# Half-precision compares in the routing of a mixture of experts, and its multiplies shared between ACT and POOL

**Profile.** The page is one execution under the profiler, slowest core; times in us unless marked ns, Lnnn a source line. Parts: engine busy times, 40 slices in busy tenths (PEclk is TensorE's granted clock), DMA queues, the critical chain, the costliest instruction groups (busy, mean ns, idle before and its releaser), DMA issues.

```text
span 2888.5 us, 39766 instructions
## 1 busy us (share of the span) xinstructions
PE 2444.2 (85%) x9584; PEld 1593.6 (55%) x9584; DVE 1606.2 (56%) x4935; ACT 757.9 (26%) x2284; POOL 1575.2 (55%) x1662
## 2 busy tenths in 40 slices
PE   7999788778766998996898988888887874999994
PEld 3344355444435886444555555544545553888883
DVE  7755565867765324635666766577776764111113
ACT  3599422222312222220111111111110112232331
POOL 1377677777762552004777777577777771222220
PEclk9999899798877999998999999999999896999997
DMA  5311233334444776535556556433334443665665
GB/s 198 132 60 60 83 106 106 102 108 120 120 117 144 230 239 198 196 146 184 181 174 190 172 171 192 140 106 105 106 106 116 124 120 102 208 220 204 205 216 182
DMA packets 210660, 432.24 MB, mean 150 GB/s; under 512 B 39760, under 2 KB 129678, under 8 KB 201006
## 3 DMA queue, kind: packets, MB, share of 16 engines
q1 hardware_dynamic: 131528, 234.19, 24.2%
q0 software_dynamic: 75440, 192.81, 22.7%
q10 hardware_dynamic: 3510, 3.20, 0.3%
HBM read 326.29 MB, written 103.77 MB: 149 GB/s over the span
## 4 chain that ended last, share of the span: by engine, by line
PE 40%; DMA 8%; DVE 7%; issue 3%; POOL 2%; DVEq 1%; ACT 1%; SPq 0%; POOLq 0%; ACTq 0%
PE pb L698 9%; PE pb L990 7%; PE pb L977 7%; DMA Gf<-hx_d,gid 6%; PE pb L731 5%; PE pb L422 4%; PE pb L764 2%; POOL Gf L632 2%; PE pb L770 1%; DVE xc L1106 1%; DVE oh L1076 1%; DMA hst<-y_d 1%; PE pb L815 1%; PE pb L708 1%; PE pb L752 1%
## 5 line engine op out<-in xcount | busy, mean ns | idle before, releaser
L632 POOL DMA_INDIRECT Gf<-hx_d,gid x1245 | 1192.1, 957 | 605.1 <-issue 412.8
L698 PE MATMUL pb<-Gf,oh 128*128 128x256 f32 (+1 forms) x2490 | 790.7, 426 | 241.5 <-DMA Gf<-hx_d,gid 154.0
L698 PEld LDWEIGHTS pb<-Gf,oh 128*128 128x128 f32 x2490 | 451.6, 203 | 532.5 <-issue 230.5
L1106 DVE TENSOR_TENSOR xc<-xc,pb 128x264 f32 (+1 forms) x830 | 349.2, 421 | 292.9 <-PE pb L698 266.7
L1076 DVE TENSOR_SCALAR oh<-iota,dstl,inv 128x128 f32<-128x128 f32 x830 | 300.6, 363 | 0.1
L1024 ACT ACTIVATE moe<-pb,parT 128x256 f32<-128x256 f32 (+1 forms) x384 | 170.0, 447 | 424.7 <-PE pb L977 419.3
L660 POOL DMA_INDIRECT y_d<-moe,desr x112 | 111.9, 999 | 264.9 <-DVE moe L1638 241.2
L1106 DVE TENSOR_TENSOR accb<-accb,pb 128x256 f32 x415 | 173.1, 417 | 136.8 <-PE pb L698 121.5
L654 POOL DMA_INDIRECT moe<-xn_d,tokr x112 | 108.9, 972 | 249.7 <-PE pb L965 150.4
L1859 POOL DMA_INDIRECT rec_d<-accb x154 | 154.8, 1005 | 152.2 <-DVEq L2155 102.9
L731 PE MATMUL pb<-tmpb,xT 128*128 128x512 f32 x400 | 197.5, 619 | 0.5 <-ACT xT L1368 0.5
(11 more groups left out here) (373 smaller groups left out, 3232.5 us busy)
## 6 DMA issues: line engine op xcount, KB each, us to landing
hx_d<-hst SPq DMA_DIRECT2D x74, 1024.0 KB
tmpb<-in_L_ffn_W_dram SPq DMA_DIRECT2D x32, 1024.0 KB, 5.5
accb<-in_L_ffn_W_dram SPq DMA_DIRECT2D x32, 1024.0 KB, 5.9
Gf<-hx_d,gid POOLq DMA_INDIRECT x1245
tmpb<-in_L_ffn_W_dram SPq DMA_DIRECT2D x32, 512.0 KB, 4.1
accb<-in_L_ffn_W_dram SPq DMA_DIRECT2D x32, 512.0 KB, 4.5
moe<-dl_d SPq DMA_DIRECT2D x52, 256.0 KB, 3.7
b2c<-in_L_ffn_b_dram SPq DMA_DIRECT2D x64, 128.0 KB, 5.6
```

The lines of the kernel that those rows point to most:

```text
L632: nc.gpsimd.indirect_dma_start(G[:, q, 0:D], None, hx2_d if n == 2 else hx_d, bass.IndirectOffsetOnAxis(gid[:, c:c + 1], axis=0)).then_inc ...
L698: nc.tensor.matmul(pb[bank[c % len(bank)]][:, 0:width], oh[:, k % OHN, :], G[:, q, 0:width], start=True, stop=True).then_inc(s_sg, 1)
L1106: v.tensor_tensor(at, at, pb[bank[c % len(bank)]][:, 0:width], ALU.add).then_inc(s_acc, 1)
```

**Timings so far.**

| | us |
|---|---|
| median of 3 runs (lowest, highest) | 2894.93 (2891.92, 2896.76) |
| profiled execution | 2890.31 |
| its span | 2888.5 |
| PE busy | 2444.2 (85%) |
| DVE busy | 1606.2 (56%) |
| POOL busy | 1575.2 (55%) |
| ACT busy | 757.9 (26%) |
| mean granted clock of TensorE | 0.93 |

**Computes.**

```python
def moe(x, Wg, W1, b1, W2, b2):
    logits = x @ Wg
    topk_vals, topk_idx = jax.lax.top_k(logits, 2)
    topk_w = jax.nn.softmax(topk_vals, axis=-1)
    combine = (one_hot(topk_idx, 8) * topk_w[..., None]).sum(axis=1)
    h = act(jnp.einsum('td,edh->teh', x, W1) + b1)
    y = jnp.einsum('teh,ehd->ted', h, W2) + b2
    return x + jnp.einsum('ted,te->td', y, combine)

x = x + gnn0(layernorm(x)) + mix0(layernorm(x)); x = x + moe0(layernorm(x))
x = x + gnn1(layernorm(x)) + mix1(layernorm(x)); x = x + moe1(layernorm(x))
```

**Change tried.** The whole numbers to compare (`posuf`, `possf`) and the row of column numbers (`iotah`, a new copy made once) are stored in half precision, in place of single precision; all of them are below 2048 and keep their value. The compares alternate between the first and the second choice for each group of five tiles. ACT multiplies the unit one-hots of the first choice only, and POOL those of the second, five tiles in one instruction. PE takes the groups in the order in which they are made. The accumulations per table keep their order.

```diff
--- before.py
+++ after.py
@@ -217,8 +217,9 @@
         pos = sm[:, 384:384 + 2 * T].rearrange("p (m t) -> p m t", m=2)
         posi, posu, poss = [sm[:, 904 + 2 * T * n:904 + 2 * T * (n + 1)].bitcast(I32).rearrange("p (m t) -> p m t", m=2)
                             for n in range(3)]
-        posuf, possf = [sm[:, 904 + 2 * T * n:904 + 2 * T * (n + 1)].rearrange("p (m t) -> p m t", m=2)
-                        for n in range(3, 5)]
+        posuf, possf = [sm[:, 904 + 2 * T * 3 + T * n:904 + 2 * T * 3 + T * (n + 1)].bitcast(F16)
+                        .rearrange("p (m t) -> p m t", m=2) for n in range(2)]
+        iotah = sb("iotah", [128, 128], F16)
         dA, dN, dS, dV = [sm[:, 904 + UNITS * n:904 + UNITS * (n + 1)] for n in range(4)]
         dG = sm[:, 440:440 + UNITS]
         var = sm[0:P, 356:372]
@@ -341,6 +342,8 @@
         s_cmb = sem("s_cmb")
         s_rt = sem("s_rt")
         s_moh = sem("s_moh")
+        s_meqp = sem("s_meqp")
+        s_mohp = sem("s_mohp")
         s_meq = sem("s_meq")
         s_mph = sem("s_mph")
         s_minv = sem("s_minv")
@@ -660,6 +663,10 @@
                     g.indirect_dma_start(y2_d, bass.IndirectOffsetOnAxis(desr[:, u:u + 1], axis=0), ysb[k % 2][:, a, :], None)\
                         .then_inc(s_ys[k % 2], 16)
 
+            for t in range(0, T, U):
+                pool.wait_ge(s_meqp, TI * n + t // U + 1)
+                g.tensor_tensor(mU[:, 1, t:t + U, :], mU[:, 1, t:t + U, :],
+                                pay[:, t:t + U].unsqueeze(2).to_broadcast([128, U, UNITS]), ALU.mult).then_inc(s_mohp, 1)
             for z in range(2):
                 pool.wait_ge(s_xd[z], 16 * (((n + 1) * T + 1 - z) // 2))
             pool.wait_ge(s_tok, n + 1)
@@ -937,13 +944,13 @@
 
         def invert_rows_pe(pe, n):
 
-            for m in range(2):
-                for t in range(T):
-                    if t % U == 0:
-                        pe.wait_ge(s_moh, 2 * TI * n + TI * m + t // U + 1)
-                        pe.wait_ge(s_mph, 2 * TI * n + TI * m + t // U + 1)
-                    last = nc.tensor.matmul(pb[3 - m][:, 0:UNITS], mP[:, m, t, :], mU[:, m, t, :],
-                                            start=(t == 0), stop=(t == T - 1))
+            for i in range(TI):
+                for m, made in ((0, s_moh), (1, s_mohp)):
+                    pe.wait_ge(made, TI * n + i + 1)
+                    pe.wait_ge(s_mph, 2 * (TI * n + i) + m + 1)
+                    for t in range(U * i, U * (i + 1)):
+                        last = nc.tensor.matmul(pb[3 - m][:, 0:UNITS], mP[:, m, t, :], mU[:, m, t, :],
+                                                start=(t == 0), stop=(t == T - 1))
             last.then_inc(s_minv, 1)
 
         def moe_pe(pe, n):
@@ -1007,13 +1014,13 @@
             ac = nc.scalar
             act.wait_ge(s_v2a, (4, 5)[n])
             ac.activation(qs[:, T:2 * T], qs[:, 0:T], ACT.Exp).then_inc(s_a2v, 1)
-            for m in range(2):
-                for t in range(T):
-                    if t % U == 0:
-                        act.wait_ge(s_meq, 2 * TI * n + TI * m + t // U + 1)
-                    last = ac.activation(mU[:, m, t, :], mU[:, m, t, :], ACT.Copy, scale=pay[:, t:t + 1])
-                    if t % U == U - 1:
-                        last.then_inc(s_moh, 1)
+            for t in range(T):
+                if t % U == 0:
+                    act.wait_ge(s_meq, TI * n + t // U + 1)
+                last = ac.activation(mU[:, 0, t, :], mU[:, 0, t, :], ACT.Copy, scale=pay[:, t:t + 1])
+                if t % U == U - 1:
+                    last.then_inc(s_moh, 1)
+
             def hidden(r, h, z):
                 i = 2 * r + h
                 width = HALF if half(h, z) else SLOT
@@ -1510,6 +1517,8 @@
             def each(a):
                 return a.unsqueeze(2).to_broadcast([P, T, NE])
 
+            if n == 0:
+                ch(v.tensor_copy(iotah[:, :], iota[:, 0:128]))
             dve.wait_ge(s_nl, T * (n + 1))
             for m in range(2):
                 src_ = scn[:, :, :] if m else lg[:, :, :]
@@ -1579,13 +1588,13 @@
             ch.step(v.tensor_copy(posuf, posu))
             ch(v.tensor_copy(possf, poss))
 
-            for m in range(2):
-                for t in range(0, T, U):
-                    ts = slice(t, t + U)
+            for t in range(0, T, U):
+                ts = slice(t, t + U)
+                for m, made in ((0, s_meq), (1, s_meqp)):
                     v.tensor_tensor(mU[:, m, ts, :], posuf[:, m, ts].unsqueeze(2).to_broadcast([128, U, UNITS]),
-                                    iota[:, 0:UNITS].unsqueeze(1).to_broadcast([128, U, UNITS]), ALU.is_equal).then_inc(s_meq, 1)
+                                    iotah[:, 0:UNITS].unsqueeze(1).to_broadcast([128, U, UNITS]), ALU.is_equal).then_inc(made, 1)
                     v.tensor_tensor(mP[:, m, ts, :], possf[:, m, ts].unsqueeze(2).to_broadcast([128, U, 128]),
-                                    iota[:, 0:128].unsqueeze(1).to_broadcast([128, U, 128]), ALU.is_equal).then_inc(s_mph, 1)
+                                    iotah[:, :].unsqueeze(1).to_broadcast([128, U, 128]), ALU.is_equal).then_inc(s_mph, 1)
             ch(v.tensor_scalar(dG, iota[:, 0:UNITS], 128.0, None, ALU.mult))
             ch(v.tensor_scalar(dG, dG, pvoid, None, ALU.add))
             dve.wait_ge(s_minv, n + 1)
```

**Predicted.** It took DVE's ten compare pairs to bound each routing, with ACT about 1.2 us behind. A gain of 0.7 us against stalls of 1.5 made 0.8 later per routing, 1.6 in all: 2896.5 us, range 2886 to 2902.

**Outcome.** The edit hardly moved the run time (+0.19%).

| us | before | after |
|---|---|---|
| median of 20 runs (lowest, highest) | 2892.99 (2888.88, 2900.66) | 2899.25 (2893.78, 2904.76) |
| span of the profiled execution | 2888.5 | 2892.4 |
| first routing, first compare to DVE's copy out of PSUM | 12.8 | 14.0 |
| second routing, the same | 12.75 | 13.97 |

The ratio is 1.0019, 95% interval 1.0011 to 1.0026: 5.5 us slower, between 3.2 and 7.5 (the two medians are 6.3 apart). PSUM is the memory into which PE writes its products. The table's last two rows are of the profiled executions and are differences of start times: of the second routing 2425.32 less 2412.57 before, and 2429.89 less 2415.92 after.

What follows compares the result with a forecast made beforehand.

Steps and rivals of the forecast that it cites:

- The compares keep their pace in half precision: DVE's compares in each routing: half precision brings no speed, both stay at 1.04 ns per column, 1.095 us a pair.
- ACT stands only 1.2 us behind DVE: End of each routing's compares: ACT trails DVE by about 1.2 us, the most that halving ACT's share gives back.
- The end of each routing comes 0.7 us earlier: After the last 280-column compare: POOL's multiply (0.6 us) and the last matmuls (0.41) let DVE resume 0.7 us earlier.
- POOL and DVE hold each other up: In each routing, while both read two operands: five multiplies of 0.6 us, half of it suffered, cost 1.5 us.
- the prediction's own rule, half of five: Stall per routing: half the time of five POOL multiplies of 0.6 us is suffered, 1.5 us.
- strongest way to slower: In each routing: a POOL multiply takes 1.2 us, stalls DVE throughout, 6 us less 0.7, so 2905.5; slower by over 0.2%: 0.13.
- The sum, +1.6 us and "within 0.2%": Both routings: net 0.8 us later each, 1.6 in all, less than 0.1%; within 0.2% given 0.70.
- The way to faster: DVE's compares pack two columns a cycle: 5.2 us per routing go, 2884.5, or 2889 with POOL's stalls; chance 15%.
- What follows moves one for one: After each routing: POOL's gathers wait for it, so later work shifts by as much as the routing does.

**Why the prediction was right and where it was short.**

The main cause: DVE's compares stand while POOL's multiply runs, which lengthens each of the two routings from 12.75 to 13.97 us. That is 2.4 us of the 5.5 measured (3.2 to 7.5); the rest no trace places. With the multiplies put back on ACT, and all else of the change kept, the routing was back at 12.75 us and the kernel at 1.0002 (0.9993 to 1.0010) of the time before; for the whole change it was 1.0019 (1.0011 to 1.0026).

- *The compares keep their pace in half precision.* Right: 0.45 and 0.82 us as before, where POOL doesn't disturb them. A probe of 640 columns took 0.83 us with one value repeated along the innermost axis and 0.49 with two full rows. The Trainium skill (Vector Engine (DVE) Microarchitecture Reference, 5.1 Performance modes) states that one element read again and again in such an instruction left it at one element a cycle, while a row read again and again did not; the probes agree on both.
- *ACT stands only 1.2 us behind DVE, so that halving its share gives little.* Right: ACT drops out of the chain of waits.
- *The end of each routing comes 0.7 us earlier.* Measured was 0.62, and that is luck. The prediction let POOL begin at 2422.9, gave its multiply 0.6 us and the last matmuls 0.41, and had DVE resume near 2424.6. With the pauses of 0.06 and 0.12 us that the trace before shows on either side of the matmuls, these terms give 2424.1, a gain of 1.2 us. The multiply takes 1.17 us and not 0.6, and that took the missing half microsecond back.
- *POOL and DVE hold each other up, 1.5 us per routing.* The mechanism was right and this term was too small. It was put as half of five multiplies of 0.6 us; measured are four compares of 0.90 in place of 0.45 us, 1.8 us. A fifth stall, of the tensor_scalar behind the last multiply (0.64 in place of 0.19), hides behind POOL and PE. Here too errors offset each other: with a multiply at 1.17 us the prediction's own rule, half of five, would have given 2.9 us. POOL suffers as well: with three further multiplies behind each, three in a row took 2.87 us beside compares and 2.12 (0.65 each) after them. One by itself beside compares took 1.17. The prediction's strongest way to slower had such a multiply of 1.2 us and a loss of 6 us per routing, as DVE would stand for all of it. It did not: the 640-column compare that is under way when the multiply starts keeps its 0.82 us, and DVE stands only for the rest. How much of the 1.17 is waiting and how much is the start of an instruction that stands alone, no run separates.
- *Why it happens.* The same multiply on a spare tile that nobody waits for stalled the compares just as much (0.90 us, routing 14.09), so no wait and no shared tile is behind it. Four memsets, which last longer (1.50 us in all) but read nothing, stalled no compare. The compares with single-precision operands stalled the same. So it is the multiply itself, and most likely its reading from SBUF, the on-chip memory of the tiles: the memsets wrote the same spare tile and read none. They are shorter too (0.33 us each) and another operation, and no POOL instruction that only reads was tried. The Trainium skill (SBUF — State Buffer, Who interferes with whom) states that a DVE instruction with two SBUF inputs contends with a GpSimd instruction that reads SBUF and not with one that only writes; these runs agree with both halves for the compares.
- *The sum, +1.6 us and "within 0.2%".* The kernel landed inside the range (2899.25 us, between 2886 and 2902) and inside 0.2% by its ratio of 1.0019, but the sum is short. Of its terms, the stall is 0.3 us short per routing, and the gain 0.1 us too large: with them right the sum is 2.4 us, a ratio of 1.0008, and the interval measured at first begins at 1.0011. That both terms came so near is partly luck, as both go by the price of one multiply, 0.6 us where it is 1.17, and the error goes opposite ways. The time forecast, 2896.5 us, is also helped by its base: the kernel before had a median of 2894.93 in three runs and of 2892.99 in twenty.
- *The way to faster.* It did not come about. Its sum has slips besides: ten compares in 6.2 us in place of 11 give 4.8 us per routing, 5.5 with the 0.7 at the end, and not 5.2, and a stall of 1.5 us in each routing would make 2887.5 of 2884.5, not 2889.
- *What follows moves one for one.* Supported: with three more multiplies each time the two routings grew by 13.7 us, 14.7 counted to POOL's first gather, and the kernel by 15.1 (9.6 to 20.9).

Open: the remaining loss of some 3 us. The first 20 runs say 3.2 to 7.5 us in all, twelve runs in a second session a ratio of 1.0004 to 1.0025; together they make 1.0018 (1.0012 to 1.0024, an estimate), some 5 us, of which the routings are 2.4. The traces can't place the rest. The stretch between the first routing's copy and the second's first compare was 1519.9 us before (892.65 to 2412.57), 1520.0 in one execution of the changed kernel (895.9 to 2415.92) and 1528.5 in another of the same program (895.4 to 2423.91). In that last one PE was busy for 1319.7 us of the stretch at a mean granted clock of 0.93, before the change for 1311.3 at 0.94. That scatter is larger than what is looked for.

The first compare started at 879.9 us before and at 881.9 and 881.4 in the two traces of the changed kernel. But it was as late with the multiplies on ACT (882.9), a kernel that was no slower in time, and with the compares in single precision (883.1). The one trace of the kernel before is of one of its quicker executions (2890.31 us at a clock of 0.930, against a median of 2892.99), so that no part of the change can be blamed for this.

Two leads are left. That the half-precision part alone costs some microseconds is not borne out (1.0002 with it and without POOL, though the interval reaches 1.0010); a cost that needs both parts was not excluded. And in the second session the changed kernel's executions had a mean granted clock of 0.921, those of the kernel before 0.924; with the multiplies on ACT it was 0.924 against 0.923. Whether the clock falls because of the change, and what that costs, no run shows.

**What to carry to other kernels.**

Work moved from ACT to POOL beside two-input DVE instructions isn't free even where POOL is idle and its result early: in these runs a two-input compare beside a multiply of POOL stood, for 0.45 us per multiply of 280 columns, and beside a memset it did not. Before storing operands in half precision for speed, look at the innermost step of every operand: one value repeated there kept the old pace (0.83 us for 640 columns, 0.49 with full rows). And measure how far the engine left behind trails the next one; here it was 1.2 us, the most that any relief of ACT could give while the compares kept their pace. When a forecast lands, check the terms and not only the sum: here one price was off by a factor of two in two terms of opposite sign.

**What the runs showed of the hardware.**

- A POOL tensor_tensor of 280 half-precision columns took 0.65 us once the compares were over (three in 2.12), 0.74 to 1.12 in a row beside them (three in 2.87) and 1.10 to 1.17 by itself beside them; a compare of 280 columns behind it took 0.90 us in place of 0.45.
- A single-input tensor_scalar of 56 columns on DVE was longer behind POOL's multiply as well: 0.64 us in place of 0.19.
- POOL's memsets of 280 columns (four in 1.50 us) left the compares at 0.44 us, but two single-input tensor_scalars beside them took 0.23 and 0.35 us in place of 0.19 and 0.25.
- Two executions of one program differed by 8.5 us in a stretch of 1520 us, the slower one at a mean granted clock of 0.93 and the other at 0.94 there, so a change of 2 us shows in a stage of the trace long before it shows in the time.
